# Scores and row maxima of two heads in the two halves of the array's rows, six products of parts in place of nine

## The diff under test

Four heads lie in two pairs. The heads of a pair (0 and 1, 2 and 3) have their rows in partitions 0 to 63 and 64 to 127, and their matmuls contract 64 rows (62 in the first pass) and write different banks, one right after the other. Of the nine products of parts the three smallest are left out, so that 48 rows hold the six others and the last two of each half carry the maxima. The mask is added in four matmuls (two halves of the identity by two halves of rows) instead of one per bank. In the first pass a `max_bank` tile holds at most 512 keys, for up to four heads; where there are more keys a second tile's maxima go to `nlow` and the two are joined before the maxima are split. In the second pass score tiles are made two at a time, of two heads for 256 queries or fewer, else of one, and value products come two pairs behind instead of three or four tiles. Loads come in twice as many DMAs, of 24, 16 and 8 rows.

```diff
@@ -22,9 +22,8 @@
 HG = H // G
 VW = 32
 PARTS = 3
-KBLK = 5
-KROWS = PARTS * PARTS * HD
-TOP = P - 2
+R = P // 2
+TOP = R - 2
 NLAT, LH, LD = 64, 4, 32
 LCH = S // NLAT
 E8 = 8
@@ -38,11 +37,12 @@
 MAX_RING, ST_RING = 2, 3
 SLOTS, SLOT = 6, 256
 HQ = TPB // 2
-STORES = 3 * 16
-LOADS = 2 * PARTS * 16
+STORES = 2 * 16
+LOADS = 2 * 2 * PARTS * 16
 
 
 class Plan:
+
 
 
 
@@ -68,15 +68,16 @@
                 self.steps.append((m[0], m[1], m[2], m[3], n == 0, n == len(mine) - 1, m[4]))
         self.tiles = []
         for s in self.steps:
-            per = 1 if s[3] > 256 else 2 if s[3] > P else 4
-            self.tiles.append([tuple(range(j, j + per)) for j in range(0, G, per)])
+            self.tiles.append([((0,), (1,)), ((2,), (3,))] if s[3] > 256 else [((0, 2), (1, 3))])
         self.maxes = []
         for qb in range(TPB):
-            k0 = max(0, (qb - 1) * P) if local else 0
-            nk = (qb + 1) * P - k0
-            per = 1 if nk > 512 else 2 if nk > 256 else 4
-            for j in range(0, G, per):
-                self.maxes.append((qb, tuple(range(j, j + per)), k0, nk))
+            end = (qb + 1) * P
+            runs = [(max(0, (qb - 1) * P), end)] if local else [(k, min(k + CH, end)) for k in range(0, end, CH)]
+            for k0, k1 in runs:
+                nk = k1 - k0
+                mask = nk if local else P if k1 == end else 0
+                for pairs in ((0, 1),) if nk <= 256 else ((0,), (1,)):
+                    self.maxes.append((qb, pairs, k0, nk, mask))
         self.second = min(n for n, m in enumerate(self.maxes) if m[0] >= HQ)
         self.ring = list(range(len(self.maxes)))
         self.ring.insert(self.second + MAX_RING, "a")
@@ -283,13 +284,14 @@
         O = sb("attn_out", [P, TILES, D])
         QKP = [sb(f"qk_split{b}", [P, 2, PARTS, S], BF16) for b in range(B)]
         k_full = sb("k_full", [P, S])
-        QA = [sb(f"q_rows{i}", [P, CPB, G, CH], BF16) for i in range(2)]
-        KA = [sb(f"k_rows{i}", [P, G, S], BF16) for i in range(2)]
+        QA = [sb(f"q_rows{i}", [P, CPB, G // 2, CH], BF16) for i in range(2)]
+        KA = [sb(f"k_rows{i}", [P, G // 2, S], BF16) for i in range(2)]
...
-        nmax = sb("neg_max", [P, G, TPB])
-        nmax2 = sb("neg_max_parts", [P, 2, P // (G * HQ), G, HQ], BF16)
+        nmax = sb("neg_max", [P, 2, G // 2, TPB])
+        nlow = sb("neg_max_low_keys", [P, 2, G // 2, TPB])
+        nmax2 = sb("neg_max_parts", [P, 2, P], BF16)
         nrow = [sb(f"neg_max_rows{i}", [2 * G * HQ, P], BF16) for i in range(2)]
         rsum = sb("rsum", [P, 2, TPC, 2 * G])
 
@@ -311,11 +313,12 @@
         idb = sb("ident_b", [P, P], BF16)
         halves = sb("ones_by_half", [P, P])
         eye2 = sb("ident_twice", [P, BD])
-        k_ones = sb("k_ones", [2, CH], BF16)
+        last2 = sb("last_two_rows", [P, 1], BF16)
+        eyeh = sb("ident_by_half", [P, 2, P], BF16)
         k_one = sb("one", [P, 1])
-        caus_n = sb("causal_n", [P, P], BF16)
-        loc_n = sb("local_n", [P, 2 * P], BF16)
-        loc_t = sb("local_t", [P, 2 * P], BF16)
+        caus_n = sb("causal_n", [P, 2, P], BF16)
+        loc_n = sb("local_n", [P, 2, 2 * P], BF16)
+        loc_t = sb("local_t", [P, 2, 2 * P], BF16)
         lat_m = sb("latent_mask", [P, TPB, NLAT])
         row0 = sb("row_masks", [P, 2])
         rk_m = sb("rk_mask", [LD, LH])
@@ -433,11 +436,20 @@
         def by_dim(w):
             return w[:, 0:2 * D].rearrange("p (i d h) -> p i d h", i=2, d=HD)
 
-        def clear_spare(memset, i):
-
-
-            memset(KA[i][BD:P, :, :].rearrange("p g t -> p (g t)").bitcast(F32), 0.0).then_inc(s_spare[i], 1)
-            memset(QA[i][BD:P, :, :, :].rearrange("p c g t -> p (c g t)").bitcast(F32), 0.0).then_inc(s_spare[i], 1)
+        def half_rows(e, n=R):
+            return slice(e * R, e * R + n)
+
+        def clear_spare(eng, i):
+
+
+            eng.memset(QA[i][:, :, :, :].rearrange("p c g t -> p (c g t)").bitcast(F32), 0.0).then_inc(s_spare[i], 1)
+            eng.tensor_copy(KA[i][:, :, :].rearrange("p g t -> p (g t)"),
+                            last2[:, 0:1].broadcast_to([P, G // 2 * S])).then_inc(s_spare[i], 1)
+
+        def max_parts(half, a):
+
+            v = nmax2[:, half, 0:2 * G * HQ].rearrange("p (e a i q) -> p e a i q", e=2, a=2, i=G // 2)
+            return v[:, :, a, :, :]
 
         def tiles_of(b):
             return slice(b * TPB, (b + 1) * TPB)
@@ -473,65 +485,70 @@
...
-        def pe_max_tile(pe, g, e):
-            qb, heads, k0, nk = g.plan.maxes[e]
-            if e in (0, g.plan.second):
-                pe.wait_ge(s_load[g.par][e > 0], (g.n // 2 + 1) * LOADS)
+        def pe_max_tile(pe, g, n):
+            qb, pairs, k0, nk, m = g.plan.maxes[n]
+            if n in (0, g.plan.second):
+                pe.wait_ge(s_load[g.par][n > 0], (g.n // 2 + 1) * LOADS)
             mask = loc_n if g.plan.local else caus_n
-            bank = D_RING.fill(pe, "max", "core")
-            stride = 1024 // len(heads)
-            m = nk if g.plan.local else P
-            for u, j in enumerate(heads):
-                at = u * stride
-                for k in range(0, nk, 512):
-                    w = min(512, nk - k)
-                    mm = nc.tensor.matmul(bank[:, at + k:at + k + w],
-                                          QA[g.par][0:TOP, qb // HQ, j, qb % HQ * P:(qb % HQ + 1) * P],
-                                          KA[g.par][0:TOP, j, k0 + k:k0 + k + w], start=(at + k) % 512 == 0,
-                                          stop=False, skip_group_check=True)
-            per_bank = max(1, 512 // stride)
-            for u in range(0, len(heads), per_bank):
-                part = bank[:, u * stride:(u + per_bank) * stride].rearrange("p (h k) -> p h k", h=per_bank)
-                mm = nc.tensor.matmul(part[:, :, nk - m:nk], idb[:, :],
-                                      mask[:, None, mask.shape[1] - m:].broadcast_to([P, per_bank, m]),
-                                      start=False, stop=True, skip_group_check=True)
+            bank = D_RING.fill(pe, "max", "core")[:, :].rearrange("p (e i k) -> p e i k", e=2, i=len(pairs))
+            for u, i in enumerate(pairs):
+                for e in range(2):
+                    rows = half_rows(e, TOP)
+                    mm = nc.tensor.matmul(bank[:, e, u, 0:nk],
+                                          QA[g.par][rows, qb // HQ, i, qb % HQ * P:(qb % HQ + 1) * P],
+                                          KA[g.par][rows, i, k0:k0 + nk], start=u == 0, stop=m == 0,
+                                          skip_group_check=True)
+            for r in range(2 if m else 0):
+                w = m if g.plan.local or r == 0 else R
+                for e in range(2):
+                    rows = half_rows(e)
+                    mm = nc.tensor.matmul(bank[:, e, :, nk - w:nk], eyeh[rows, r, :],
+                                          mask[rows, r, None, mask.shape[2] - w:].broadcast_to([R, len(pairs), w]),
+                                          start=False, stop=r == 1, skip_group_check=True)
             mm.then_inc(D_RING.full, 1)
 
         def pe_max_rows(pe, g, half):
             pe.wait_ge(s_nmax[half], g.n * 2 + 2)
             rows = D_RING.fill(pe, f"rows{half}", "core")[:, :].bitcast(BF16)
-            nc.tensor.transpose(rows[:, 0:P], nmax2[:, half, :, :, :].rearrange("p a j q -> p (a j q)"),
-                                idb[:, :]).then_inc(D_RING.full, 1)
-
-        def pe_score_tile(pe, g, k, m):
+            nc.tensor.transpose(rows[:, 0:P], nmax2[:, half, :], idb[:, :]).then_inc(D_RING.full, 1)
+
+        def pe_score_pair(pe, g, k, m):
             c, kb, q0, nq, _, _, mask = g.plan.steps[k]
             if k in (0, g.plan.chunk) and m == 0:
-                pe.wait_ge(s_rows[k > 0], (g.n + 1) * 16)
-            heads = g.plan.tiles[k][m]
+                pe.wait_ge(s_rows[k > 0], (g.n + 1) * 32)
+            tiles = g.plan.tiles[k][m]
             masks = mask is not None and g.plan.local
-            bank = A_RING.fill(pe, f"score{g.n}.{k}", "core")
-            for u, j in enumerate(heads):
-                at = u * nq
-                mm = nc.tensor.matmul(bank[:, at:at + nq], KA[g.par][:, j, kb * P:(kb + 1) * P],
-                                      QA[g.par][:, c, j, q0 - c * CH:q0 - c * CH + nq], start=u == 0,
-                                      stop=not masks, skip_group_check=True)
-            if masks:
-                part = bank[:, 0:len(heads) * nq].rearrange("p (h q) -> p h q", h=len(heads))
-                mm = nc.tensor.matmul(part[:, :, 0:mask[1]], idb[:, :],
-                                      loc_t[:, None, mask[0]:mask[0] + mask[1]].broadcast_to([P, len(heads), mask[1]]),
-                                      start=False, stop=True, skip_group_check=True)
-            mm.then_inc(A_RING.full, 1)
+            banks = [A_RING.fill(pe, f"score{g.n}.{k}", "core") for _ in tiles]
+            n = len(tiles[0])
```

(138 more changed lines are left out.)

22 lines of the change are left out of this document (10 added, 12 removed).

## The computation

```python
# block a: window of 128 keys (blocks of 128 queries)
scores = jnp.einsum('bhnqd,bhnkd->bhnqk', qb, kb) * scale
scores = jnp.where(allowed, scores, NEG)
attn = jax.nn.softmax(scores, axis=-1)
out = jnp.einsum('bhnqk,bhnkd->bhnqd', attn, vb)
...
# ffn block, twice
qkv = (x @ qkv_w.T).reshape(b, s, 3, H, hd).transpose(2, 0, 3, 1, 4)
q, k, v = (qkv[0], qkv[1], qkv[2])
a = jnp.einsum('bhqd,bhkd->bhqk', q, k) * hd ** (-0.5)
mask = jnp.triu(jnp.ones((s, s), dtype=bool), 1)
a = jax.nn.softmax(jnp.where(mask, -1000000000.0, a), axis=-1)
return jnp.einsum('bhqk,bhkd->bhqd', a, v).transpose(0, 2, 1, 3).reshape(b, s, d) @ o_w.T
```

## Where the time went without the edit

| | before |
|---|---|
| time, median of 3 (lowest, highest) | 1045.94 us (1037.51, 1048.23) |
| the profiled execution: its time | 1051.38 us |
| its span | 1049.6 us |
| TensorE matmuls (PE) busy | 877.6 us, 84% |
| TensorE weight loads (PEld) busy | 458.8 us, 44% |
| VectorE (DVE) busy | 677.8 us, 65% |
| ScalarE (ACT) busy | 499.2 us, 48% |
| GpSimd (POOL) busy | 186.5 us, 18% |
| DMA | 47.92 MB |
| mean granted TensorE clock | 0.941 of full |

### Its profile

The page is one execution under the profiler, slowest core; times in us unless marked ns, Lnnn a source line. Parts: engine busy times, 40 slices in busy tenths (PEclk is TensorE's granted clock), DMA queues, the critical chain, the costliest instruction groups (busy, mean ns, idle before and its releaser), DMA issues.

```text
span 1049.6 us, 16359 instructions
## 1 busy us (share of the span) xinstructions
PE 877.6 (84%) x6417; PEld 458.8 (44%) x6417; DVE 677.8 (65%) x1201; ACT 499.2 (48%) x936; POOL 186.5 (18%) x242
## 2 busy tenths in 40 slices
PE   5699899797878999988899878878988788799867
PEld 2356465454433444433545324335443244354244
DVE  8494755765877877765657847655677477557333
ACT  3235144344444767554345644544456444356731
POOL 6012300030001321111121501111205011001120
PEclk9899789998988999999999989999999899899998
DMA  3513311124100131100000041000001400011000
GB/s 109 124 48 115 121 47 39 32 58 116 47 24 23 34 117 47 47 24 1 24 24 24 28 109 37 24 1 24 24 24 41 107 26 23 7 33 31 21 1 21
DMA packets 54748, 47.92 MB, mean 46 GB/s; under 512 B 7624, under 2 KB 54416, under 8 KB 54544
## 3 DMA queue, kind: packets, MB, share of 16 engines
q1 hardware_dynamic: 52816, 46.33, 16.2%
q10 hardware_dynamic: 1856, 0.55, 0.2%
HBM read 32.81 MB, written 13.63 MB: 44 GB/s over the span
## 4 chain that ended last, share of the span: by engine, by line
PE 53%; DVE 28%; DMA 5%; ACT 4%; issue 4%; SPq 3%; POOL 3%; ACTq 1%; DVEq 0%
DVE neg_max L1171 14%; PE pv_bank L554 12%; PE max_bank L499 10%; PE score_bank L526 7%; DMA k_rows<-qk_parts 4%; PE max_bank L506 3%; PE max_bank L788 3%; PE max_bank L772 3%; PE max_bank L587 2%; SPq L1531 2%; PE max_bank L727 2%; ACT probs L956 1%; DVE stats L1184 1%; PE score_bank L531 1%; DVE pv_t L1402 1%
## 5 line engine op out<-in xcount | busy, mean ns | idle before, releaser
L956 ACT ACTIVATE probs<-score_bank 128x512 f32<-128x512 f32 (+1 forms) x728 | 394.7, 582 | 393.3 <-PE score_bank L526 250.4
L1171 DVE TENSOR_REDUCE neg_max<-max_bank 128x4 f32<-128x1024 f32 (+7 forms) x416 | 422.2, 1046 | 205.7 <-PE max_bank L506 202.6
L499 PE MATMUL max_bank<-k_rows,q_rows 126*128 126x256 bf16 (+3 forms) x1024 | 231.4, 325 | 91.3 <-DVE neg_max L1171 44.5
L526 PE MATMUL score_bank<-q_rows,k_rows 128*128 128x512 bf16 (+3 forms) x1056 | 253.0, 317 | 10.4 <-DMA q_rows<-neg_max_rows 4.5
L1588 POOL TENSOR_SCALAR_AFFINE_SELECT probs<-probs 128x512 f32<-128x512 f32 x128 | 83.6, 659 | 591.9 <-ACT probs L956 591.9
L554 PE MATMUL pv_bank<-probs,v_all 128*9 128x512 f32 (+3 forms) x2112 | 181.6, 461 | 3.0 <-POOL probs L1588 2.5
L499 PEld LDWEIGHTS max_bank<-k_rows,q_rows 126*128 126x128 bf16 x1024 | 82.2, 101 | 209.0 <-DVE neg_max L1171 91.1
L526 PEld LDWEIGHTS score_bank<-q_rows,k_rows 128*128 128x128 bf16 x1056 | 92.1, 101 | 88.7 <-issue 29.9
L554 PEld LDWEIGHTS pv_bank<-probs,v_all 128*9 128x9 f32 x2112 | 44.8, 91 | 108.1 <-issue 77.0
L506 PE MATMUL max_bank<-causal_n,ident_b 128*128 128x128 bf16 (+1 forms) x448 | 88.7, 233 | 0.0
L506 PEld LDWEIGHTS max_bank<-causal_n,ident_b 128*128 128x128 bf16 x448 | 44.1, 100 | 45.4 <-issue 4.1
(11 more groups left out here) (210 smaller groups left out, 767.8 us busy)
## 6 DMA issues: line engine op xcount, KB each, us to landing
q_rows<-qk_parts SPq DMA_DIRECT2D x144, 96.0 KB
k_rows<-qk_parts SPq DMA_DIRECT2D x144, 96.0 KB
qk_parts<-qk_split SPq DMA_DIRECT2D x24, 384.0 KB, 3.4
qk_parts<-qk_split SPq DMA_DIRECT2D x12, 256.0 KB, 4.0
b_qkv_w<-L_attn_b_w_qkv SPq DMA_DIRECT2D x1, 1536.0 KB, 6.9
x<-L_attn_a_x SPq DMA_DIRECT2D x2, 512.0 KB, 5.6
out<-x SPq DMA_DIRECT2D x2, 512.0 KB, 3.2
q_rows<-neg_max_rows SPq DMA_DIRECT2D x48, 8.0 KB
```

What stands on the lines that cost most here:

```text
L499: mm = nc.tensor.matmul(bank[:, at + k:at + k + w], QA[g.par][0:TOP, qb // HQ, j, qb % HQ * P:(qb % HQ + 1) * P], KA[g.par][0:TOP, j, k0 + ...
L526: mm = nc.tensor.matmul(bank[:, at:at + nq], KA[g.par][:, j, kb * P:(kb + 1) * P], QA[g.par][:, c, j, q0 - c * CH:q0 - c * CH + nq], start ...
L956: nc.scalar.activation(PR[:, heads[0]:heads[0] + len(heads), own:own + nq], bank[:, 0:len(heads) * nq].rearrange("p (h q) -> p h q", h=len ...
L1171: v.tensor_reduce(nmax[:, heads[0]:heads[0] + nh, qb], src[:, :, 0:nk], AX.X, ALU.max, negate=True).then_inc(D_RING.empty, 1)
```

## A guess before measuring

The prediction took TensorE to bound the kernel: 1046 us, minus 89 for halved score and maxima products, plus 15 for more mask matmuls, gave 972 us, range 925 to 1015 us.

## Timing with the edit

Change in run time: +3.7%.

The changed kernel takes 1082.8 us (median of 4 runs, 1077.3 to 1085.7) against 1044.9 us before (median of 4 now, 1037.5 to 1048.2): a ratio of 1.037, 95% interval 1.030 to 1.044. It is slower. The profiled execution has a span of 1083.1 us. That of the kernel before took 6.5 us more than its median, so differences between the two traces are good to some microseconds.

A forecast was written before the change was run, and what follows sets the result against it.

The forecast's parts named there:

- Do the row halves run at once?: Score and maxima products: the two row halves overlap, halving streamed columns; quarter arrays took 4.4 us against 4.0 us.
- the rival as the prediction put it: Row halves' matmuls do not overlap: nothing saved, doubled masks add 42 us, about 1088 us; chance of slower 0.09.
- Is half of a line's share of the chain what can be saved?: Products L499 and L526, 10% and 7% of the chain, 178 us: half of that, 89 us, goes.
- Does TensorE, 84% busy against 65%, bound the loop?: Causal and window groups: TensorE bounds, busy 85.59 of 100 and 209.68 of 240 us; VectorE 61.71 and 156.52.
- VectorE at some 70%: VectorE's columns stay unchanged; it goes to some 70% busy, still under TensorE or level with it.
- Twice the mask matmuls, plus 15 us: Mask line L506, 3% of the chain, 31 us: twice as many matmuls of fewer rows add half, 15 us.
- Part of the saving is lost where TensorE waits for two of three score banks: Score tiles: TensorE, in fixed order, waits for two banks at once and loses part of the saving; no size given.

## Review

### Why the prediction was wrong

The forecast was 972 us, from 1046 - 89 + 15. Measured were 1082.8 us against 1044.9. **The main cause has two parts.** The saved streaming was worth almost nothing, because VectorE's row maxima hold the loop at nearly the same length: with the product columns of the kernel before halved, and the exponential's scale at 0, the time went from 1043.3 to 1033.7 us. And the twofold number of load DMAs cost some 22 to 25 us: cutting the loads in two on the kernel before cost 25 us, leaving half of them out of the changed kernel, with their bytes, gave 21.6 us back. With the 9 us of the end and 2 or 3 of the start that are not the loads', 1045 - 10 + 22 to 25 + 12 makes 1069 to 1072 us, an estimate; the last 11 to 14 us are not explained.

**Do the row halves run at once? Right.** Two products in different halves take hardly longer than one: the maxima's matmuls went from 231.4 to 150.2 us busy and the scores' from 253.0 to 153.9 us. The Trainium skill, "TensorE: Matmul & The Clock Gate", Part 3 (Packing small matmuls — row/col tiling), says that matmuls whose operands lie in distinct row groups run concurrently; this case's trace agrees, where at full speed a pair of score products of 512 columns takes 0.39 us from start to end, and one such product took 0.39 us before. So the rival as the prediction put it, halves that do not overlap, 1088 us, came near in time and was wrong in its mechanism.

**Is half of a line's share of the chain what can be saved? This step failed.** The prediction took 10% and 7% of the chain for the products of maxima and of scores (L499 and L526), 178 us, and put half of it, 89 us, into the sum. But the chain is one path, and the runs show that another, through VectorE, was nearly as long. The kernel before, with parts of its work halved (the exponential's scale is 0 in all but the first field):

| | products in full | product columns halved |
|---|---|---|
| maxima in full | 1043 to 1045 us | 1033.7 us |
| maxima over half the columns | 984.9 us | 944.9 us |

Less streaming brings 10 us as long as VectorE takes its maxima in full, and 32 to 40 us when it doesn't (by ratios or by medians); lighter maxima bring 60 us by themselves. With halved columns alone, TensorE's 99 us less of work turned into waits for the maxima (44.5 to 80.6 us, the largest) and into time at half speed (124 to 212 us).

**Does TensorE, 84% busy against 65%, bound the loop? Only with VectorE.** The prediction read the bound from busy shares and held that VectorE at some 70% would stay beneath. But VectorE's maxima take 1.2 us for a tile of 1024 columns, and TensorE must wait for them with a ring of two tiles, and side work lies between them. Halving the maxima moved the time six times as far as halving the products (it took 174 us off VectorE's busy time, the other 99 us off TensorE's). The changed kernel bears it out: its sixteen causal groups took 707.5 us (711.5 before, 703.9 with halved columns in the kernel before), with VectorE 69% busy, and it fell by 59 us when its maxima were halved. VectorE is not all that holds it, though. With the maxima halved, the causal groups of the changed kernel took 660.1 us and those of the kernel before 658.7 us, products in full; with halved columns they took 630.1 us. These 30 us stay open. The Trainium skill, "Perfetto Trace Analysis", Identifying the Most-Contended Engine, says that the busy share of matmuls is a poor measure of how near TensorE is to its limit, as matmuls are pipelined; the trace agrees, since halving that engine's columns at 84% busy moved the time by 0.9%. The Trainium skill, "TensorEngine Tiling (Array Packing)", PSUM Bottleneck, warns that tiling speeds up TensorE and not the emptying of PSUM. The trace agrees: the maxima's products fell from 231.4 to 150.2 us busy, and VectorE's reading of them did not (422.2 and 422.6 us).

**The clock was not in the sum.** The granted clock fell from 0.941 to 0.881. In the last group TensorE streamed a pair in 0.39 us, or 0.61 us at the lower level, and then waited some 0.8 us for ScalarE, again and again; over 15 us of this the clock was 0.68, where it had been 1.00, and sixteen value products took 3.58 us instead of 1.90. Making every product of the changed kernel twice brought the clock back to 0.946 and cost 26 us for 89 us more of busy time. The Trainium skill, "TensorE: Matmul & The Clock Gate", Part 1 (The HAM clock gate), says that the clock gate follows how busy the array has been lately; that, by these runs, is the direction. How much of the time the clock took by itself no run tells.

**Twice the mask matmuls, plus 15 us: wrong sign for the engine.** More instructions of fewer rows ran side by side, and the mask matmuls' busy time fell from 176.3 to 144.3 us. What they did to the time was not measured alone.

**Loads: missing from the sum.** The chain before showed DMA k_rows 4% and SPq 2%, which said that loads lay on the path. Twelve issues for a load instead of six (and two DMAs for the rows of maxima instead of one) take 6.2 us instead of 3.2 in SyncE's queue, though the load is a third smaller. In the groups with the window the next group's maxima wait for it: those groups went from 228.8 to 250.2 us, and with half the loads left out to 221.3 us.

**Part of the saving is lost where TensorE waits for two of three score banks: the wait came, its cost is open.** TensorE's waits for ScalarE grew from 3.5 to 67.2 us. With single tiles in the causal groups they fell to 14.5 us, and the time stayed at 1082.4 us; but those tiles also gave up the side-by-side scores (153.9 to 225.9 us busy). With VectorE's maxima halved the wait is 83.4 us, against 14.3 us in the kernel before with columns and maxima halved, and may be part of the open 30 us.

**Start and end, not foreseen, read from the traces only.** The start grew by 7 us. The first maxima were transposed 2.5 us later, perhaps by GpSimd, which builds masks in halves in linked steps (its inverse root for the second batch started at 11.4 us and now starts at 16.2 us; no run took this apart). Then their rows waited some 4 us more behind 48 row loads in place of 24; with each load cut in two, the kernel before sent them 4.5 us later as well. The end grew by 9 us, with the slower value products described above.

### What to carry to other kernels

A line's share of the chain of waits is not the price of its work: 89 us stood for half of the products here, and halving them brought 10. Before making one engine faster, take that engine's work away crudely (here, half the columns) and see the time: here this would have priced the idea at 1%. Look for the partner that the engine shares a short ring with. And count DMA issues as work of their queue wherever a load stands between two groups: the same bytes in twice the DMAs were a loss of 2%.

### What was not expected of the hardware

The granted clock went down when TensorE got less to do and up when it got useless work: 0.897 with half the product columns in the kernel before, 0.941 in full, 0.881 in the changed kernel, 0.946 with its products made twice. An issue of a row load holds SyncE's queue for some 0.38 us at 96 KB and for 0.36 to 0.37 us (medians) at 16 to 48 KB, so smaller loads are hardly issued faster, and twelve of them instead of six moved the kernel before by 25 us.
